# Choosing two experts per image by sorting eight logits and searching their positions

## The edit

Each image's logits are sorted as soon as they are copied: `max` writes the eight values of a token in descending order, and `max_index` finds the positions of those values (it is two instructions on VectorE, a load of the values and a search). The first two positions are turned to numbers and compared with 0 to 7, which gives the two masks `pick`, and their sum is `sel16`. This last step (`picks`) is done for the twelve blocks of images 0 to 5 before the logits of images 6 and 7 are copied, and for the other four blocks at the end. The maxima, comparisons and the lowered copy `rest` of the kernel before are gone. The sorted values and positions lie in a part of the weight buffer that is free at this time.

```diff
--- before.py
+++ after.py
@@ -182,8 +182,8 @@
         tiles_wide = place(3, wide + P * QUART, TCOL * 2 * NBLK).rearrange("p (i q) -> p i q", q=2 * NBLK)
         xn = place(2, 0, 2 * NBLK * XC).bitcast(F32).rearrange("p (k n) -> p k n", n=XC)
 
-        eq = view(1152, NBLK * E).rearrange("p (k e) -> p k e", e=E)
-        rest = view(1280, NBLK * E).rearrange("p (k e) -> p k e", e=E)
+        top = work(3840, NBLK * 8).rearrange("p (k n) -> p k n", n=8)
+        top_at = work(3840 + NBLK * 8, NBLK * 8).bitcast(U32).rearrange("p (k n) -> p k n", n=8)
         pay = work(2048, 1280).bitcast(F16).rearrange("p (v i q) -> p v i q", v=2, i=TCOL)
 
         xg = view(0, UNROLL * XC).rearrange("p (s n) -> p s n", s=UNROLL)
@@ -224,7 +224,7 @@
         trs64 = sb("trs64", [P, NBLK])
         minus_half = sb("minus_half", [P, NBLK])
         lg = sb("lg", [P, NBLK, E])
-        best = sb("best", [P, 2, NBLK])
+        best = sb("best", [P, NBLK, TOP_K])
         sgl = sb("sgl", [P, NBLK, E])
         sel16 = sb("sel16", [P, NBLK, E], F16)
         cnt = sb("cnt", [P, E])
...
@@ -1313,6 +1314,28 @@
                 return v.tensor_copy(lg[:, 2 * b:2 * b + 2, :],
                                      ps[:, TURN_BANK[b % 3], 0:2 * E].rearrange("p (k e) -> p k e", k=2)).then_inc(lg_done, 1)
 
+            def two_best(b):
+
+                dve.wait_ge(lg_done, b + 1)
+                for k in (2 * b, 2 * b + 1):
+                    ins = v.max(out=top[:, k, :], in_=lg[:, k, :])
+                ins.then_inc(top_done, 1)
+                dve.wait_ge(top_done, b + 1)
+                for k in (2 * b, 2 * b + 1):
+                    ins = v.max_index(out=top_at[:, k, :], in_max=top[:, k, :], in_values=lg[:, k, :])
+                ins.then_inc(top_found, 1)
+
+            def picks(first, end):
+
+                at, n = slice(2 * first, 2 * end), 2 * (end - first)
+                dve.wait_ge(top_found, end)
+                link(v.tensor_copy(best[:, at, :], top_at[:, at, 0:TOP_K]))
+                link(v.tensor_tensor(out=pick[:, :, at, :],
+                                     in0=cc("tiles")[:, 0:E].unsqueeze(1).unsqueeze(1).broadcast_to([P, TOP_K, n, E]),
+                                     in1=best[:, at, :].rearrange("p k a -> p a k").unsqueeze(3).broadcast_to([P, TOP_K, n, E]),
+                                     op=ALU.is_equal))
+                return v.tensor_tensor(out=sel16[:, at, :], in0=pick[:, 0, at], in1=pick[:, 1, at], op=ALU.add)
+
             def gated_rows(b):
 
                 dve.wait_ge(sig_done, b + 1)
@@ -1341,27 +1364,16 @@
                     field_rows(1)
                 if b >= 3:
                     t_logits(b - 3)
+                    two_best(b - 3)
                 if b == B - 1:
                     t_logits(b - 2)
+                    two_best(b - 2)
                 stats_t(b)
-            t_logits(B - 2)
-            t_logits(B - 1)
-            dve.wait_ge(lg_done, B)
-            spread = lambda x: x.unsqueeze(2).broadcast_to([P, NBLK, E])
-            rev = cc("rev").unsqueeze(1).broadcast_to([P, NBLK, E])
-            source = lg
-            for a in range(TOP_K):
-                link(v.tensor_reduce(out=best[:, 0, :], in_=source[:, :, :], axis=AX_X, op=ALU.max))
-                link(v.tensor_tensor(out=eq, in0=source[:, :, :], in1=spread(best[:, 0, :]), op=ALU.is_equal))
-                link(v.tensor_tensor(out=eq, in0=eq, in1=rev, op=ALU.mult))
-                link(v.tensor_reduce(out=best[:, 1, :], in_=eq, axis=AX_X, op=ALU.max))
-                link(v.tensor_tensor(out=pick[:, a], in0=rev, in1=spread(best[:, 1, :]), op=ALU.is_equal))
-                if a == 0:
-                    source = rest
-                    v.scalar_tensor_tensor(out=rest[:, :, :], in0=pick[:, 0], scalar=LOW, in1=lg[:, :, :],
-                                           op0=ALU.mult, op1=ALU.add).then_inc(logit_done, 1)
-                    dve.wait_ge(logit_done, 1)
-            v.tensor_tensor(out=sel16[:, :, :], in0=pick[:, 0], in1=pick[:, 1], op=ALU.add).then_inc(sel_done, 1)
+            picks(0, B - 2)
+            for b in (B - 2, B - 1):
+                t_logits(b)
+                two_best(b)
+            picks(B - 2, B).then_inc(sel_done, 1)
             dve.wait_ge(prefix_mm, 1)
 
 
```

More of the change, by code:

```diff
@@ L324, in build @@
         xThi_done = sem("xThi_done")
-        logit_done = sem("logit_done")
+        top_done = sem("top_done")
+        top_found = sem("top_found")
         sel_done = sem("sel_done")
```

## The computation

```python
xt = x.reshape(b * l, d)
E = Wg.shape[1]                              # 8 experts
S = jax.nn.sigmoid(xt @ Wg)
G, I = jax.lax.top_k(S, 2)                   # the two best, the lower index first where equal
h = jax.nn.gelu(jnp.einsum('nd,edf->enf', xt, W1) + b1[:, None, :])
y = jnp.einsum('enf,efd->end', h, W2) + b2[:, None, :]
combine = jnp.zeros((N, E)).at[jnp.arange(N)[:, None], I].add(G)
out = jnp.einsum('ne,end->nd', combine, y)
```

## Where the time went without the edit

| what | value |
|---|---|
| time, median of 3 runs (lowest to highest) | 325.17 us (324.91 to 326.5) |
| time of the profiled execution | 327.24 us |
| its span | 325.4 us |
| PE busy | 302.5 us (93%) |
| DVE busy | 238.5 us (73%) |
| ACT busy | 186.0 us (57%) |
| POOL busy | 175.0 us (54%) |
| chain that ended last, by engine | PE 48%, DMA 20%, DVE 13%, issue 9%, POOL 4% |

### Its profile

How to read it: one execution, slowest core, us unless ns; L and a number is a source line. 1 busy time by engine, 2 the same in 40 slices (tenths; PEclk the granted TensorE clock), 3 DMA queues, 4 the chain that set the end, 5 groups by cost and what they waited for, 6 DMA issues and landing times.

```text
span 325.4 us, 8831 instructions
## 1 busy us (share of the span) xinstructions
PE 302.5 (93%) x3094; PEld 232.3 (71%) x3094; DVE 238.5 (73%) x648; ACT 186.0 (57%) x524; POOL 175.0 (54%) x166
## 2 busy tenths in 40 slices
PE   8999989999378889999999999999999999999990
PEld 7666335999335768888888888778888888877760
DVE  4897797596678699888888888888756555665541
ACT  4656487768834386484848585766444443544420
POOL 6346930389813245747456654547466556555243
PEclk9999999999765999999999999999999999999996
DMA  7500000022676486879486868574453534434311
GB/s 219 196 2 1 1 0 3 32 66 94 211 232 202 156 270 157 236 181 224 136 237 165 244 161 229 143 202 72 76 91 75 91 59 87 75 59 70 62 20 12
DMA packets 35835, 39.46 MB, mean 121 GB/s; under 512 B 8161, under 2 KB 32432, under 8 KB 35792
## 3 DMA queue, kind: packets, MB, share of 16 engines
q1 hardware_dynamic: 28768, 29.28, 29.8%
q0 software_dynamic: 7024, 9.62, 17.4%
HBM read 29.70 MB, written 9.18 MB: 119 GB/s over the span
## 4 chain that ended last, share of the span: by engine, by line
PE 48%; DMA 20%; DVE 13%; issue 9%; POOL 4%; ACT 2%; POOLq 2%; SPq 0%; ACTq 0%
DMA out<-xt,idx 17%; PE ps L1029 9%; PE ps L1014 5%; PE ps L1018 5%; PE ps L1016 5%; PE ps L1030 5%; PE ps L805 3%; PE ps L821 3%; POOL out L597 3%; PE ps L838 2%; PE ps L957 2%; POOL fb L585 2%; DMA fb<-xn_rows,idx 2%; DMA cst<-const 2%; PE ps L848 2%
## 5 line engine op out<-in xcount | busy, mean ns | idle before, releaser
L757 ACT ACTIVATE fb<-ps,b1t 128x128 f32<-128x128 f32 (+7 forms) x312 | 81.7, 375 | 83.2 <-issue 81.5
L1029 PE MATMUL ps<-wt,fb 128*128 x312 | 117.0, 379 | 0.1
L1014 PE MATMUL ps<-fb,wt 128*128 128x128 f16 (+7 forms) x624 | 114.3, 214 | 2.0 <-DVE fb L1452 2.0
L1016 PE MATMUL ps<-fb,wt 128*128 128x128 f16 (+7 forms) x624 | 114.3, 214 | 0.0
L1018 PE MATMUL ps<-fb,wt 128*128 128x128 f16 (+7 forms) x624 | 114.2, 214 | 0.0
L597 POOL DMA_INDIRECT out<-xt,idx x39 | 67.8, 1738 | 83.3 <-DMA out<-xt,idx 47.1
L1030 PE MATMUL ps<-wt,fb 128*128 x312 | 85.0, 272 | 0.0
L1014 PEld LDWEIGHTS ps<-fb,wt 128*128 x624 | 61.0, 98 | 32.5 <-issue 2.7
L585 POOL DMA_INDIRECT fb<-xn_rows,idx x39 | 53.0, 1359 | 28.2 <-DVE idx L1438 11.5
L1016 PEld LDWEIGHTS ps<-fb,wt 128*128 x624 | 60.4, 98 | 3.4
L1018 PEld LDWEIGHTS ps<-fb,wt 128*128 x624 | 60.4, 98 | 0.0
(11 more groups left out here) (212 smaller groups left out, 404.1 us busy)
## 6 DMA issues: line engine op xcount, KB each, us to landing
wt<-w SPq DMA_DIRECT2D x32, 512.0 KB, 5.0
b2t<-b SPq DMA_DIRECT2D x36, 128.0 KB, 3.8
xn_rows<-wt SPq DMA_DIRECT2D x8, 264.0 KB, 3.4
out<-xt SPq DMA_DIRECT2D x8, 256.0 KB, 2.1
xt<-x_tok SPq DMA_DIRECT2D x4, 256.0 KB, 4.4
xt<-x_tok SPq DMA_DIRECT2D x2, 512.0 KB, 7.5
fb<-xn_rows,idx POOLq DMA_INDIRECT x39, 4.5
out<-xt,idx POOLq DMA_INDIRECT x39, 4.4
```

The lines of the kernel that those rows point to most:

```text
L757: a = nc.scalar.activation(hid[:, s, f * P:f * P + ROWS[n]], h_ps(s)[:, f * P:f * P + ROWS[n]], ACT.Gelu_apprx_tanh, bias=b1t[:, bias_load ...
L1014: pe.matmul(dst, hi, xT[:, s, c * P:c * P + rows], start=(c == 0 and f % 4 == 0), stop=False, skip_group_check=True)
L1016: pe.matmul(dst, hi, xT[:, s, (2 + c) * P:(2 + c) * P + rows], start=False, stop=False, skip_group_check=True)
L1029: pe.matmul(y_ps(s), hhi[:, s, f * P:(f + 1) * P], w, start=(f == 0), stop=False)
```

## Forecast, written ahead of the run

VectorE was taken to bound the stretch up to the expert masks. Masks at 86.7 in place of 89.36 give 2.6 us, less 0.1 for a slip: 325.2 - 2.5 = 322.7 us, between 321.6 and 324.3.

## Measured

New time over old: 0.9922, so faster.

The changed kernel takes 323.95 us (median of 20 executions) and the kernel before 326.49 us beside it: ratio 0.9922, 95% interval 0.9907 to 0.9937, so 2.5 us less.

A forecast was written before the change was run, and what follows sets the result against it.

The forecast's parts named there:

- The main cause: Between last map and first expert tile: TensorE stops 4.28 us for the expert masks alone; what they gain, the kernel gains.
- The gaps: VectorE idles 0.82 us ahead of an image's gating; the first six images' sorts and searches, 0.65 us each, fit there.
- slip of the loop: 0.1 us taken off the gain for a slip in the loop or in the first weight loads.
- busy without a gap up to its stop: TensorE up to the last map: busy without a gap, then stopped for 4.28 us.
- the copy of the last logits at 85.44: On VectorE: after this copy come one image's choice (0.65 us) and three small operations (0.6); masks at about 86.7.
- the 1.25 expected: VectorE behind the last logits' copy: one image's choice, 0.65 us, and three small operations, 0.6 with gaps.
- the way to slower: Fillers ahead of the first tile take 7.3 us, 1.4 more; half-clock tile loses 2.8: 326.9 us; slower overall 0.03.
- the stated range: Whole kernel: between 321.6 and 324.3 us around the forecast 322.7.

## Looking back

### Why the prediction was right in its sum, and which term was off

- **The main cause.** The prediction said that TensorE waits for nothing but the expert masks and that everything behind hangs on them. So it is: with the last masks held up by 8.2 us of further work on VectorE the kernel took 331.10 us beside 323.76 for the changed kernel, 7.34 us for masks that came 7.35 later. That these two agree to 0.01 us is luck, as the two profiled spans differ by 6.0; but in all eight profiles taken, the time from the last mask to the first expert matmul, less the 18 filler matmuls on this way (their results are read by nobody), is 13.22 to 13.26 us. The change is faster because its last mask ends at 87.36 us and not at 89.36.
- **What makes the masks early.** It is the two halves of the change together. With the sorts and searches all put behind the last logits the kernel took 1.0029 of the kernel before (0.9997 to 1.0061); with the old comparing passes split into twelve blocks early and four late it took 1.0005 (0.9962 to 1.0049), as the early part ran until 86.31 us, past the last logits. The sort is dearer in total, but falls into small pieces of an image each, which fit where VectorE waited. Behind the copy of the last logits the old choice takes 3.92 us (85.44 to 89.36) and the new one 1.37 (85.99 to 87.36): 2.55 us less.
- **The gaps.** The prediction took 0.65 us for an image's sorts and searches and expected the first six to fit into gaps of VectorE, the last statistics at 83.5 and twelve blocks' masks at 84.3. An image took 0.56 us, and the two moments were 83.45 and 84.31. No slip of the loop reached TensorE: its last transposes start at 81.42 us, and at 81.46 before. Two small things in the prediction were wrong without weight in the sum: TensorE isn't busy without a gap up to its stop (it waits 0.78 us for ScalarE ahead of the last logits, before and after), and 89.36 less 86.7 is 2.7, not 2.6.
- **The term that was off: the copy of the last logits at 85.44.** The prediction kept it from the profile before, and so put the masks at 86.7, 2.6 us earlier than before. In both profiles of the changed kernel this copy ends later, at 85.99 and 86.05, and the masks came 2.0 and 1.9 us earlier, not 2.6. The later copy took back 0.55 of the 2.55 us that the change saves behind it; the work behind the copy was 1.37 us against the 1.25 expected. The copy waits for eight small matmuls, which took 1.28 us before and 1.87 in these two; they ran at a granted clock of 0.50, which is 1.2 GHz. The stretches of half a microsecond of the changed kernel (us; busy time of PE, PEld, DVE, ACT, POOL with instructions; granted clock; share and rate of the transfers) show it:

```profile
83.00:83.50 0.50, 0.12 (x2) 0.03 (x1) 0.47 (x4) 0.50 (x2) 0.50 (x1) 1.00 0.00 0
83.50:84.00 0.50, 0.10 (x1) 0.10 (x1) 0.47 (x2) 0.50 (x3) 0.41 (x2) 0.50 0.00 0
84.00:84.50 0.50, 0.50 (x3) 0.50 (x4) 0.43 (x4) 0.50 (x3) 0.35 (x3) 0.50 0.01 2
```

  The stretches of the kernel before in which its clock fell:

```profile
84.00:84.50 0.50, 0.50 (x5) 0.50 (x6) 0.00 (x0) 0.50 (x3) 0.38 (x2) 1.00 0.00 0
84.50:85.00 0.50, 0.50 (x5) 0.50 (x4) 0.00 (x0) 0.50 (x3) 0.50 (x1) 0.62 0.83 266
```

  The clock fell behind 84.5 us before and at 83.5 after. It isn't the change that brings this: two variants whose last masks are held up by further work on VectorE, by 2 and by 8 us, are the changed kernel up to this point, and there the same eight matmuls took 1.06 us with the clock at 1.00 until 85 us. With all sorts put behind the last logits, so without the change's early work, they took 1.87 again. The profiles part long before the edited lines run: the kernel's first 20 matmuls, the same in every variant, took 4.04 to 4.32 us in the three profiles in which the last logits took 1.87, and 4.63 to 4.64 in the five others.
- **Why the sum came out nonetheless.** From the profile before to the one after the masks give 2.00 us, the fillers take back 0.44 (6.34 us against 5.90; longer fillers were the way to slower that the prediction named), the tiles give 0.70 and the tail behind the last tile takes 0.07: 2.19 of the span. The 0.70 is no merit of the change: in the profile before two gathers came late (at 205.47 us TensorE waits 0.16 us for one, and two steps from tile to tile took 5.82 and 5.78 us where most took 5.50), and in the second profile of the changed kernel one came later still:

```profile
215.64 0.44 PE L969 MATMUL ps<-cst,fb 128*128 128x128 f32 x2 [0.85 <-DMA fb<-xn_rows,idx]
```

  The 2.5 us of the medians is thus an average over such differences, and that it equals the forecast gain of 2.5 is partly chance. The forecast time of 322.7 us was 1.25 too low: it started from 325.17, the median of three executions of the kernel before, where twenty have 326.49. So 323.95 lies in the stated range, 321.6 to 324.3, but near its upper end.
- **Left open.** How often the clock falls ahead of the last logits can't be read from so few profiles: both of the changed kernel have it, and the one of the kernel before has it in part. The worth of the early masks alone (0.7 us of the moment) wasn't resolved in the times.

### What to carry to other kernels

On a chain of dependent operations on short rows, ask what can be done as the inputs arrive: a method that is dearer in total can win if it falls apart into pieces that fit into waiting time and leaves little behind the last input. Splitting the cheaper method isn't the same, since an operation on 32 values costs two thirds of one on 128. And check such a gain with a deliberate delay of several times its size at the same place, for parts of a gain of 2.5 us in 326 (0.7 and 0.9) weren't resolved in seven to nine executions, and a delay that moved the masks by 7.35 us was, in four.

### What the runs showed of the hardware

The 18 filler matmuls, the same in every variant, took 5.33 to 6.54 us in eight profiles, and this is the whole spread between the last mask and the first tile, which is otherwise constant to 0.04 us. In the changed kernel the granted clock over the stretch from 100 to 105 us was 0.60, a mixture of 0.5 and 1.0, that is of 1.2 and 2.4 GHz. The Trainium skill, "TensorE: Matmul & The Clock Gate", section "Wait — 56ns, not 53.3ns?", gives 426.7 and 215.7 ns from one start to the next of such 512-column matmuls at the two levels, by which 18 would take an estimated 7.7 or 3.9 us; all eight lie between. Whatever else they do, these fillers put their own length on the path to the first tile, and it differs by 1.2 us between profiles of nearly the same kernel.
